# Two interleaved streams of a transformer kernel, with the second issued ten steps behind the first

**Profile.** How to read it: one execution, slowest core, us unless ns; L and a number is a source line. 1 busy time by engine, 2 the same in 40 slices (tenths; PEclk the granted TensorE clock), 3 DMA queues, 4 the chain that set the end, 5 groups by cost and what they waited for, 6 DMA issues and landing times. The chain is left out here.

```text
span 1435.8 us, 22667 instructions
## 1 busy us (share of the span) xinstructions
PE 1175.1 (82%) x8504; PEld 729.1 (51%) x8504; DVE 746.0 (52%) x2220; ACT 561.3 (39%) x1416; POOL 337.7 (24%) x440
## 2 busy tenths in 40 slices
PE   5877877787886889899858778778788868898997
PEld 3553564465534333566635535645565433345666
DVE  6877835863436932411267787348534369323112
ACT  2644653554111046333236346445631110463332
POOL 4016503621302024000040174135213020240000
PEclk9998999998887989899969989998988868998999
DMA  5001101100001000000040011021000010000100
GB/s 180 2 2 30 24 1 68 29 16 1 18 0 59 1 1 1 1 30 30 15 156 2 1 30 24 1 74 31 9 1 18 5 55 1 1 2 0 30 30 15
DMA packets 15823, 35.78 MB, mean 25 GB/s; under 512 B 4192, under 2 KB 8288, under 8 KB 14944
## 3 DMA queue, kind: packets, MB, share of 16 engines
q1 hardware_dynamic: 15712, 34.29, 7.6%
HBM read 25.78 MB, written 1.05 MB: 19 GB/s over the span
## 5 line engine op out<-in xcount | busy, mean ns | idle before, releaser
L428 PE MATMUL ps<-normal,place 128*128 128x512 f32 x384 | 193.6, 643 | 0.0
L438 PEld LDWEIGHTS ps<-place,region 128*128 128x128 f32 x1472 | 169.7, 192 | 15.8 <-issue 14.4
L438 PE MATMUL ps<-place,region 128*128 128x128 f32 x1472 | 170.5, 275 | 0.0
L428 PE MATMUL ps<-place,hT 128*128 128x512 f32 x224 | 123.9, 680 | 28.5 <-DVE normal L1161 26.7
L1002 ACT ACTIVATE region<-ps,place 128x512 f32<-128x512 f32 x128 | 88.0, 687 | 128.6 <-PE ps L428 125.9
L1392 DVE SCALAR_TENSOR_TENSOR y<-ps,gates,y 128x128 f32<-128x128 f32 x128 | 36.0, 344 | 183.1 <-PE ps L438 183.1
L428 PEld LDWEIGHTS ps<-normal,place 128*128 128x128 f32 x384 | 72.1, 206 | 93.2 <-issue 50.0
L1434 POOL TENSOR_SCALAR small<-mv 128x4 f32<-128x4 f32 x32 | 7.4, 230 | 469.2 <-DVE mv L1040 469.2
L1481 POOL TENSOR_TENSOR rn<-rn,mhalf 128x8 f32<-128x8 f32 x64 | 112.4, 1756 | 5.3
L831 ACT ACTIVATE probs<-probs,nm 128x77 f32<-128x77 f32 x256 | 88.5, 347 | 61.4 <-DVE nm L1132 61.1
L419 PE MATMUL ps<-cs,probs 128*77 128x128 f32 (+1 forms) x512 | 78.9, 290 | 31.7 <-ACT probs L859 20.2
(11 more groups left out here) (215 smaller groups left out, 2077.2 us busy)
## 6 DMA issues: line engine op xcount, KB each, us to landing
place<-experts_in SPq DMA_DIRECT2D x16, 512.0 KB, 3.9
region<-region SPq DMA_DIRECT2D x56, 130.0 KB, 2.3
place<-weights SPq DMA_DIRECT2D x4, 1668.0 KB, 11.4
place<-constants SPq DMA_DIRECT2D x2, 2048.0 KB, 7.6
wt<-weights SPq DMA_DIRECT2D x2, 640.0 KB, 6.1
place<-weights SPq DMA_DIRECT2D x2, 600.0 KB, 3.8
x<-x_in SPq DMA_DIRECT2D x4, 256.0 KB, 3.6
cs<-constants SPq DMA_DIRECT2D x2, 512.0 KB, 5.1
```

The lines of the kernel that those rows point to most:

```text
L428: last = nc.tensor.matmul(bank[0:rows, 0:cols], lhsT, rhs, start=(i == 0), stop=(i == len(terms) - 1))
L438: last = nc.tensor.matmul(bank[:, t * cols:(t + 1) * cols], lhsT, rhs, start=(i == 0), stop=(i == len(pairs) - 1))
```

**Starting point.**

- median of 3 runs: 1438.88 us
- profiled execution: 1437.38 us
- span in the trace: 1435.8 us
- PE busy: 1175.1 us (82%)
- PE weight loads: 729.1 us (51%), overlapping PE
- DVE busy: 746.0 us (52%)
- ACT busy: 561.3 us (39%)
- POOL busy: 337.7 us (24%)
- mean granted PE clock: 0.911

**Reference program.**

```
x = x + cross_attention(norm(x), ctx, mask)      # stage A: 16 heads of 8, 77 context tokens
x = x + ffn(norm(x))                             # stage B: two layers, each
    #   shift_token, qkv, l2norm and rotary, local attention (8 heads of 64, window 64),
    #   then shift_token, layer norm, a * gelu(g) with 341 hidden, back to 128
x = x + autocorrelation(norm(x), ctx)            # stage C: FFT of q and k, correlation, its 6 peaks per head,
    #   softmax of them, values rolled and summed (done as products with DFT tables)
x = x + causal_attention_and_moe(norm(x))        # stage D: layer norm, causal attention with 16 heads,
    #   layer norm, 8 experts of 512, top 2
```

**Modification.** Stream 1 starts ten steps (ticks of `alternate`) after stream 0. A stream that has issued the step `D k` stops until the other has issued it too; from there on they go step by step as before. So each round begins with ten steps of stream 0 alone and ends this part with ten steps of stream 1 alone. The transfers of SyncE that belong to a step are moved into a generator of the same kind, with the same waits; those that need both streams are issued in the second stream's step.

```diff
+LAG = 10
...
             lanes = [stream_program(st) for st in streams]
             names = [[] for _ in streams]
+            joined = [False] * STREAMS
+            tick = 0
             while any(lane is not None for lane in lanes):
                 for i in range(STREAMS):
-                    if lanes[i] is None:
+                    if lanes[i] is None or joined[i] or tick < i * LAG:
                         continue
                     try:
                         names[i].append(next(lanes[i]))
                     except StopIteration:
                         lanes[i] = None
+                    else:
+                        joined[i] = names[i][-1] == "D k"
+                if all(joined):
+                    joined = [False] * STREAMS
+                tick += 1
...
+                    def stream_program(st):
+
+                        behind = st.index == STREAMS - 1
+                        for step in steps_seen["steps"]:
+                            if step[0] == "B v" and step[2] < TILES:
+                                shift_values(st, step[1], step[2])
+                            if step == ("B w2", 0) and behind and last_stage in "CD":
+                                for other in streams:
+                                    sp.wait_ge(*other.M.filled(("B w2", 0)))
+                                    sp.wait_ge(*other.biased.done(("B", 0)))
+                                sp.dma_start(place[0][:, 0:2 * TILES * SEQ], consts_dram[:, CCOL["dft"][0]:]).then_inc(fourier_in, 16)
...
+                            yield step
...
-                    if last_stage != "A":
-                        shift_values(0)
...
+                    alternate("sp", stream_program)
```

**Effect.** Slower: a run takes 11.1% more time than it did.

The kernel takes 1595.07 us, the median of 4 runs (1591.8 to 1599.47), against 1439.7 us of 4 runs of the kernel before: 1.1107 times the time, with a 95% interval of 1.1044 to 1.117. It is 155 us slower.

The account below looks back on a forecast made before the run. PE was taken to set the pace: 25 us of its idle time filled less 15.5 us lost with one stream alone gives 9.5 us a round, 19 us for two, so 1420 us, set at 1422 us; range 1390 to 1452.

Parts of the forecast that it names:

- PE sets the pace, and 25 of its 41.5 idle us are filled: Round up to the causal keys: PE limits, and the lag fills 25 of 41.5 us idle at stage edges.
- the six stretches: Stage fills, drains and layer norms of a round, where PE idles 6.7, 5.8, 9.9, 5.2, 6.5 and 7.4 us.
- One stream alone: 7 us lost at the start, 8.5 us at the end: First and last ten steps, run by one stream alone: together 15.5 us a round lost against the gain.
- the 70% of the prediction (30 of 43): Last ten steps: one stream alone takes about 30 us, where both took about 43 us.
- the predicted 26: First ten steps: one stream alone takes 26 us, where both took about 38 us, half of it 19.
- Unlike steps pay each latency twice, 1450 us: Unlike steps side by side: only 10 of 41.5 us filled, 5.5 us lost a round; slower by over 1%: 0.22.

**Why the prediction was wrong.**

**The main cause.** A stream's way through a round is a chain of its own waits, not a share of PE's time, so a stream that begins later ends later, and next to nothing of it is won back. In round one stream 1's first norm comes 30 us later and its own way takes 50 us longer, so its causal keys come 80 us later (535.3 us against 455.3); two rounds of 80 are the 155 us that were measured, to 5 us. The clearest case of the late start is the kernel with the lag in the autocorrelation only: stream 1 was held back by 38.0 us there, ran its last ten steps alone, and won back 3 us; the round was 35.1 us longer and the kernel took 1503.05 us.

**The longer way.** The 50 us are 21.0 and 14.4 us in the two local attentions and 19.8 us where stream 1's second feed-forward part runs beside stream 0's autocorrelation, less 5.6 us elsewhere. Stream 0's way is 39 us longer too, nearly all in the local attentions. Each engine takes the streams strictly in turn, so a short step waits behind a long chain of the other stream that it doesn't need: one product of stream 1 had its input at 416.8 us and started at 426.68, behind stream 0's instructions. With the next step given to the stream that is behind in estimated time, the kernel took 1538.0 us, and the loss fell from 155 to 101 us. That is what this order of issue is worth; it holds a shorter stretch alone at the end of the round as well as fewer unlike turns. With the lag ended before the autocorrelation that feed-forward part took 33.0 us again instead of 55.2, and the kernel 1549.82 us.

**"PE sets the pace, and 25 of its 41.5 idle us are filled": wrong, the step that failed first.** PE's idle time went from 260.7 to 364.3 us. PE was busy for 82% of the span, but it was the chains that set the time: a lag of three steps left PE busy for as long as before (1175.0 us against 1175.1), and the kernel took 70 us more. Those idle stretches were the latency of both streams' chains, paid once for both because equal steps came at the same time. The two streams in step were not a missed overlap, they were the overlap. The prediction had no row for its 25 us. It also called the granted clock 0.81 to 0.93 in half of the six stretches, where it is so in all six.

**"One stream alone: 7 us lost at the start, 8.5 us at the end": right in kind, too small.** This counted one stream's share as half of the time of both. The last steps of one stream alone, from its softmax weights to its keys, take 40.7 us where both took 49.1 us, 83% and not the 70% of the prediction (30 of 43); that is 16 us lost instead of 8.5. At the start stream 0 is alone until stream 1's statistics at 37.45 us, 28 us after its own, near the predicted 26. But the whole of it is lost, and not 7 us, for stream 0 is no better for it: from its first norm to the squares of its first local product it takes 97.5 us, against 98.1 us before.

**"Unlike steps pay each latency twice, 1450 us": the right direction, far too cheap.** It was named as the strongest way to the other side, and it still had 10 us filled. Nothing was filled, and stream 1's way grew by 50 us in each round.

**The clock.** It has a part, and not the first. With ten steps of lag PE was busy for 53.7 us longer on the same instructions, with the mean granted clock at 0.888 instead of 0.911, so about a third of the loss at most is slower matmuls, and where one stream was alone the granted clock was 0.66. But with three steps of lag PE was busy for exactly as long as before (1175.0 us and 1175.1), and the kernel still took 1506.32 us, 70 us more.

**What was not a cause.** SyncE's transfers in step order with no lag took 1435.54 us, ratio 1.0008. Nor do unlike parts of a local attention iteration, side by side in its steady part, account for the loss: a lag of seven steps, a whole iteration, puts equal parts side by side and took 1537.91 us, more than a lag of three with 1506.32 us.

**What stays open.** With the order by estimated time stream 1's way was still 31 us a round longer than before, and stream 0's keys came hardly sooner. A better order, contention and the clock weren't told apart for it. No run changed the local attentions alone, where both streams lost most.

**What to carry to other kernels.**

Before staggering two interleaved streams, ask what one stream alone would take: here 83% of what both took in the autocorrelation stage, so the second stream in step cost little, and a late start was added to the end almost in full. Idle time of a busy engine is room for a partner only if the partner's instructions can get to it; in strict turns of unlike steps they can stand behind the other's chain, while here equal steps side by side hid one latency for both. The place of the loss shows at once if one follows one stream's markers from stage to stage; the busy shares show only that PE fell from 82% to 77%.

**What the runs showed of the hardware that was not expected.**

One stream alone kept PE busy for 23.58 us in steps for which both streams together took 35.76 us: 1.3 times the half. The granted clock was 0.66 in the first case and 0.79 in the second, a ratio of 1.2, so the lower clock could account for most of it (an estimate from these rows). So halving the work on a chain with waits did not halve PE's busy time.
